# Nine waits taken out of GpSimd's segment gathers between two graph layers

**Trace summary.** How to read it: one execution, slowest core, us unless ns; L and a number is a source line. 1 busy time by engine, 2 the same in 40 slices (tenths; PEclk the granted TensorE clock), 3 DMA queues, 4 the chain that set the end, 5 groups by cost and what they waited for, 6 DMA issues and landing times.

```text
span 2385.5 us, 59454 instructions
## 1 busy us (share of the span) xinstructions
PE 1899.9 (80%) x15384; PEld 1657.0 (69%) x15384; DVE 1545.8 (65%) x4364; ACT 991.8 (42%) x2996; POOL 1290.8 (54%) x1324
## 2 busy tenths in 40 slices
PE   5667777778777777777777459899999999699995
PEld 5655555556555656556555349888989898699995
DVE  5476667676776767776767855444544444488887
ACT  2422223333333333333333235555555555466665
POOL 6566566666666666666665534666666666500001
PEclk8788899999999899999999669999999999899998
DMA  4465555555555555555556357777777777699996
GB/s 129 116 162 156 143 158 150 156 158 155 155 154 156 154 157 156 152 150 151 152 151 146 107 191 231 225 242 234 244 246 239 245 241 243 221 286 290 289 287 203
DMA packets 533246, 452.12 MB, mean 190 GB/s; under 512 B 59035, under 2 KB 498295, under 8 KB 533152
## 3 DMA queue, kind: packets, MB, share of 16 engines
q1 hardware_dynamic: 374544, 260.16, 38.0%
q0 software_dynamic: 53312, 138.17, 18.8%
q10 hardware_dynamic: 105296, 52.84, 7.5%
HBM read 291.57 MB, written 159.37 MB: 189 GB/s over the span
## 4 chain that ended last, share of the span: by engine, by line
PE 45%; DVE 16%; issue 14%; another core or an unknown queue 13%; DMA 3%; ACT 3%; DVEq 2%; SPq 2%; POOL 1%; ACTq 1%; POOLq 0%
PE t_ps L1588 7%; PE z_ps L1588 7%; PE m_ps L1588 7%; DVE run L1094 4%; PE z_ps L1509 3%; PE m_ps L1614 3%; PE z_ps L1614 3%; PE m_ps L1496 2%; PE t_ps L1518 2%; DVE whole L1072 2%; PE m_ps L1497 2%; PE t_ps L1614 2%; DVE oh L993 1%; DMA whole<-tab 1%
## 5 line engine op out<-in xcount | busy, mean ns | idle before, releaser
L453 POOL DMA_INDIRECT whole<-q_tab,src_ti x784 | 767.6, 979 | 451.3 <-remote 235.7
L477 POOL DMA_INDIRECT tab<-whole,row_at x392 | 407.3, 1039 | 261.5 <-issue 82.9
L1228 DVE TENSOR_SCALAR whole<-row_bc,node_id 128x768 f32<-128x768 uint8 x392 | 229.5, 627 | 319.4 <-DMA row_bc<-rel_tab 272.8
L715 ACT ACTIVATE m<-m_ps,bias 128x512 f32<-128x512 f32 x196 | 134.8, 688 | 634.6 <-remote 598.3
L1496 PE MATMUL m_ps<-ident,whole 128*128 128x128 f32 x1568 | 334.0, 291 | 49.8 <-issue 47.2
L1497 PE MATMUL m_ps<-oh,win 128*128 128x128 f32 x1568 | 317.4, 286 | 5.4 <-issue 5.4
L1496 PEld LDWEIGHTS m_ps<-ident,whole 128*128 128x128 f32 x1568 | 261.5, 205 | 68.9 <-issue 66.7
L1497 PEld LDWEIGHTS m_ps<-oh,win 128*128 128x128 f32 x1568 | 252.7, 202 | 15.0 <-issue 14.8
L1021 DVE TENSOR_TENSOR scratch<-s_ps,blk_oh 128x196 f32<-128x196 f32 x196 | 70.7, 361 | 289.0 <-remote 278.1
L1094 DVE TENSOR_TENSOR_SCAN run<-row_bc,run,z_ps 128x512 f32<-128x512 uint8 x195 | 248.4, 1274 | 0.4 <-ACT z_ps L720 0.2
L1509 PE MATMUL z_ps<-m,w 128*128 128x512 f32 x392 | 235.1, 684 | 0.0
(11 more groups left out here) (296 smaller groups left out, 3617.9 us busy)
## 6 DMA issues: line engine op xcount, KB each, us to landing
whole<-tab SPq DMA_DIRECT2D x409, 194.0 KB
win<-p_tab SPq DMA_DIRECT2D x784, 64.0 KB
seg_tab<-run_e ACTq DMA_DIRECT2D x196, 256.0 KB
win<-xw_tab SPq DMA_DIRECT2D x392, 128.0 KB
row_bc<-seg_row_tab SPq DMA_DIRECT2D x196, 128.0 KB
row_bc<-rel_tab SPq DMA_DIRECT2D x196, 96.0 KB
tab<-zeros SPq DMA_DIRECT2D x67, 200.0 KB
whole<-q_tab,src_ti POOLq DMA_INDIRECT x784
```

The costliest lines, as they stand in the source:

```text
L453: pool.indirect_dma_start(qg[:, g % RING, j, :], None, q_tab[:, :], IOA(ap=src_ti[:, t:t + 1], axis=0)).then_inc(q_ld[g % RING], 16)
L477: pool.indirect_dma_start(tab[:, :], IOA(ap=row_at[0:FR, k:k + 1], axis=0), fat[0:FR, k % RR, :], None).then_inc(fat_st[k // GK % RS], 16)
L715: nc.scalar.activation(m1[:, s, :], m1_ps[:, s, :], ACT.Relu, bias=bias12[:]).then_inc(relu1, 1)
L1228: last = V.tensor_scalar(pick[:, s, j, :], row_bc[:, s, 0:GK * SLOTS], node_id[:, j:j + 1], None, ALU.is_equal)
```

**Starting point.**

| | value |
|---|---|
| time, median of 3 runs | 2386.01 us (2383.43 to 2386.65) |
| profiled execution: time, and its span | 2387.21 us, 2385.5 us |
| mean granted TensorE clock | 0.932 |
| TensorE matmul busy | 1899.9 us (80%) |
| VectorE busy | 1545.8 us (65%) |
| GpSimd busy | 1290.8 us (54%) |
| ScalarE busy | 991.8 us (42%) |
| the 49 segment gathers | first begins at 1331.7 us, last at 1401.1 us |
| first matmul of layer 1 (L1588) | 1431.80 us |

**Reference program.**

```python
def _L0_gnn_ref(x, edge_index, W1, b1, W2, b2, W3, b3):
    h = x @ W1 + b1
    h_i, h_j = h[dst], h[src]
    e = jnp.concatenate([h_i, h_j - h_i], axis=-1)
    m = jax.nn.relu(e @ W2 + b2)
    m = jax.nn.relu(m @ W3 + b3)
    out = jax.ops.segment_max(m, dst, num_segments=N_NODES)
    return jax.nn.relu(out)

def _L1_gnn_ref(X, edge_index, edge_values, W, b):
    msgs = edge_values[:, None] * X[src]
    AX = jax.ops.segment_sum(msgs, dst, num_segments=X.shape[0])
    return jnp.einsum('nd,od->no', AX, W) + b

x = _layernorm(x + _L0_gnn_ref(x, ...), axis=-1)
x = _layernorm(x + _L1_gnn_ref(x, ...), axis=-1)
```

**Change tried.** Within the loop over the 49 gathers, GpSimd no longer waits for VectorE's sums and scales at blocks 20, 24, 26, 28, 30, 36, 38, 44 and 46. Nothing else is changed. The gathers write to blocks of their own, and VectorE still waits for a chunk's gathers.

```diff
             for s in range(UN):
                 pool.wait_ge(run_st[s], 16 * IT)
             pool.wait_ge(vals_ps, G)
-            beats = {20: (x1_sum, 1), 24: (x1_sum, 2), 26: (rstd_done, 2), 28: (x1_sum, 3), 30: (rstd_done, 3), 36: (x1_sum, 4),
-                     38: (rstd_done, 4), 44: (x1_sum, 5), 46: (rstd_done, 5)}
             for h in range(H):
-                if h in beats:
-                    pool.wait_ge(*beats[h])
                 pool.indirect_dma_start(rows[:, h, :], None, seg_tab[:, :],
                                         IOA(ap=end_i[:, h:h + 1], axis=0)).then_inc(seg_ld[chunk_of[h]], 16)
```

**Effect.** Run time went up by 0.52%.

The changed kernel takes 2396.76 us (median of 9 runs, 2391.25 to 2405.85), the kernel before 2385.49 us beside it (10 runs). The ratio is 1.0052, with a 95% interval of 1.0038 to 1.0065: slower by 0.5%, or 11.3 us. The profiled execution took 2400.7 us, its span is 2398.9 us.

What follows compares the result with a forecast made beforehand. Between the layers, a chain alternating between gathers and VectorE's chunks was taken to set the end. Of 5.2 us saved on gathers, only 2.0 us counted: 2386.0 less 2.0 gives 2384.0 us, range 2379.5 to 2390.5 us.

Steps and rivals of the forecast that it cites:

- only two of the nine waits hold anything: In GpSimd's gather loop, two waits visibly hold it, 5.8 us in all; removing the other seven removes next to nothing.
- the stream of gathers ends some 5.2 us earlier: On GpSimd, 5.8 us of waiting goes, about 0.3 us each staying as ordinary gaps, so gathers end some 5.2 us earlier.
- ScalarE's 4.02 us idle ahead of the fourth chunk's square root is independent of the gathers: Between the layers, this stall was taken as independent of the gathers, swallowing the fourth chunk's some 3.5 us earlier sums.
- the fifth chunk gains 2.0 us, since its gather is no longer held back: On VectorE, the 2.01 us wait for a held-back gather goes; sums directly follow the fourth chunk's scaling.
- what is won or lost on VectorE moves layer 1 by as much: After the fifth chunk's wait, the rest is VectorE's own work; layer 1 starts 2.0 us earlier with nothing given back.
- The strongest way to slower: VectorE's 3.72 us and ScalarE's 4.02 us idles each double without gather pauses: about 2391.7 us; slower by over 0.2% had 0.20.
- delayed fetches of instructions: Possible mechanism for the VectorE and ScalarE idles: gathers' traffic delays instruction fetches, adding 7.7 us if each idle doubled.

**Why the prediction was wrong.**

The prediction was 2384.0 us, with a range of 2379.5 to 2390.5 us, and it gave 0.68 to no change and 0.20 to slower. Measured were 2396.76 us against 2385.49 us, ratio 1.0052 (1.0038 to 1.0065). On another chip the same change gave 1.0072 (1.0052 to 1.0091).

The main cause: the 49 gathers, at one every 1.25 us without a pause, hold up VectorE, ScalarE and SyncE, and two of the waits had been pauses in which these got through. On VectorE and ScalarE it was updates of semaphores that came late, by up to 8.92 us where 0.01 us is the median. With the gathers slowed by a short idle operation ahead of each from the 21st on, 1.49 us instead of 1.25 us from one to the next, and no wait put back, the kernel ran at 0.9997 (0.9986 to 1.0008) of the kernel before, on the chip where the change itself gave 1.0072. From the start of the first gather to VectorE's last scaling it took 77.3 us, against 79.3 us before and 91.8 or 99.0 us in two traces of the change.

- **That only two of the nine waits hold anything** was right. With just these two put back, at blocks 30 and 38, the ratio was 1.0011 (1.0001 to 1.0022), which leaves the other seven little or nothing.
- **That the stream of gathers ends some 5.2 us earlier** was right in kind and nearly in size: the last gather began at 1395.4 us instead of 1401.1 us, 5.7 us earlier.
- **That ScalarE's 4.02 us idle ahead of the fourth chunk's square root is independent of the gathers** is the step that failed. The sum treated it as fixed and let it swallow a gain, and it left VectorE's 3.72 us ahead of the third chunk's aggregates as it was without a word. In the changed kernel that one grew to 6.09 us, ScalarE began the third chunk's square root 8.95 us after its input was ready, and VectorE idled another 8.09 us ahead of the fourth chunk's moments, whose inputs were there too. The 4.02 us themselves were gone: the fourth chunk's square root began 0.03 us after its last aggregate. With 25 of the 49 gathers left out, such idles were gone and the stretch took 67.3 us.
- **That the fifth chunk gains 2.0 us, since its gather is no longer held back**, rested on that step. The wait for the gather did go. But the fourth chunk's moments, ahead of it, started at 1401.38 us, later than the fifth chunk's sums had started before (1392.09 us).
- **That what is won or lost on VectorE moves layer 1 by as much** was right, with the other sign: the last scaling came 12.6 us later, layer 1's first matmuls 12.5 us.
- **The strongest way to slower was the right one in kind**: a stream without pauses lengthens the idles that end in its pauses. Its size, each idle doubled and 2391.7 us, was too small, since new stalls came beside the old ones: the 8.09 us on VectorE, and 0.79 to 1.46 us ahead of single instructions. Two rows said as much beforehand: both idles ended during or next to a pause of the gathers, and nothing on this core was named as their releaser. That deserved more than the chance of 0.20.

As the mechanism I had named delayed fetches of instructions. The traces speak against it for the long stalls. What a stalled instruction waited for was a semaphore whose update came late, and it started 0.02 us behind that update. The Trainium skill, "Runtime: NRT & Kernel Launch", section "Instruction fetch mechanics", says that each sequencer refills its instruction memory in blocks through a DMA queue of its own. Such queues do show in these traces, but none moved a packet between 1355 and 1393 us of the second trace of the changed kernel, where VectorE idled 4.92 and 8.84 us and ScalarE began 9.6 us after its input was ready. The queues of that stretch, with packets, MB and share:

```profile
q1 hardware_dynamic: 2160, 3.07, 22.3%
q0 software_dynamic: 954, 1.94, 20.1%
```

The Trainium skill, "SBUF — State Buffer", section "SBUF: two separate sides", has GpSimd and VectorE share a port pair and says that ScalarE never waits for anyone's port. Here ScalarE and SyncE were held up too, so that pair alone can't be the explanation.

Why the updates come late stays open, and so does what delays the single instructions that have no wait. The idles also outlast the gathers: in the two traces of the change VectorE stood still up to 5.1 and 5.6 us after the last gather's instruction had ended. Also open is why the gathers up to the 19th did no visible harm; they came every 1.45 us on average (26.1 us for 18 steps), more slowly than the later ones, but that was not tested. In the first trace of the change the next eleven, at 1.25 us, delayed VectorE by no more than 0.56 us at a time either.

**What to carry to other kernels.**

A wait that guards no data may still be a brake, and an engine off the critical path can have too much speed: before taking it out, look at what the other engines do in the pauses it makes. Idles that nothing of this core released, and that end when another engine's stream pauses, must not be held constant in the sum; once both traces are there, the count of the other engine's instructions in the same window (here 83 before and 26 after on VectorE) tells it at once. Where a stream of GpSimd's indirect gathers has to run beside chains of small dependent operations, try to pace it evenly: here 0.24 us more for each gather from the 21st on cost nothing that could be measured (0.9997 of the kernel with the waits) and took the stalls away. It won nothing over the waits either.

**What the hardware showed that I had not expected.**

- A stream of GpSimd's gathers of 128 rows of 512 bytes, one every 1.25 us, slows other engines, SyncE too, whose work shares no data with it. SyncE's 50 stores of zeros took 65.75 and 69.48 us beside it, 54.14 us with the two pauses of the kernel before, 39.37 us with the gathers paced at 1.49 us, and 36.18 us with no gather beside them (the traces are of three chips).
- On VectorE and ScalarE the long stalls are late updates of semaphores: 6.06, 8.92 and 8.07 us after the end of the instruction that makes them, in the first trace of the changed kernel. With the gathers paced at 1.49 us, or with 25 of them left out, none was over 0.5 us late.
- The stalls also meet instructions without a wait in the code: the last of eight aggregates started 0.79 us and 0.80 us late in the two traces of the changed kernel.
- They need little traffic: with the stores of zeros moved away, DMA moved 53 GB/s in the 30 us from 1370 us on and 52 GB/s in the 10 us behind them, and VectorE still idled 7.00 and 8.86 us.
- The changed kernel's times spread more, 2391.25 to 2405.85 us against 2382.33 to 2386.71 us before. The two traces, with stalls in different chunks, fit that, but no more executions were traced.
